# A decoder layer in float32: the order of the cross-attention pipeline, and the place of the coefficient loads in the token mixer

## What was changed

In the mixer, the coefficient loads of the next block, 8 in one place before, are issued in two places: the 4 of the first kind go ahead of `load_input_factors(n0 + 2)`, the 4 of the second kind stay where all were. In cross-attention, TensorE's order and VectorE's order within a block change: the four `largest` stand ahead of the division left over from the block before, the next block's turned tiles and queries lie between the scores, the outputs of the block before lie between `keyed` and `valued`, and `ot` gets two buffers. The bias of the values becomes a row of the matmul's operands in place of a matmul of its own, and the residual stream is loaded in three transfers in place of eight.

```diff
-            def load_coefs(u):
+            def load_coefs(u, i):
                 for j in range(J):
-                    for i, q in enumerate((0, 3)):
-                        sp.dma_start(coef[N * j:N * j + N, i], heads(st["par"][u, q], j)).then_inc(w_in, 16)
+                    sp.dma_start(coef[N * j:N * j + N, i], heads(st["par"][u, 3 * i], j)).then_inc(w_in, 16)
...
                 store_factors(n0 + 2)
+                if more:
+                    sp.wait_ge(evolved, u + 1)
+                    load_coefs(u + 1, 0)
                 load_input_factors(n0 + 2)
...
                 load_output_factors(n0 + 2)
                 if more:
                     load_small(u + 1)
-                    sp.wait_ge(evolved, u + 1)
-                    load_coefs(u + 1)
+                    load_coefs(u + 1, 1)
                 if u > 0:
                     store_x(u - 1)
                 store_factors(n0 + 3)
...
-        wvb = sb("wvb", [DC - P, DM])
+        wvb = sb("wvb", [DC - P + 1, DM])
...
-        cb = sb("cb", [DC - P, B, SK])
+        cb = sb("cb", [DC - P + 1, B, SK])
...
-        ot = sb("ot", [P, 2, XU])
+        ot = sb("ot", [P, 2, 2, XU])
...
-            for u in range(1, XNU):
-                sp.dma_start(xres[:, XA * u:XA * u + XA, :], x1v[:, XA * u:XA * u + XA, :]).then_inc(x_in, 16)
-            sp.wait_ge(x_in, 16 * (XNU - 1))
+            sp.dma_start(xres[:, XA:XF * XA, :], x1v[:, XA:XF * XA, :]).then_inc(x_next, 16)
+            sp.dma_start(xres[:, XF * XA:, :], x1v[:, XF * XA:, :]).then_inc(x_in, 16)
+            sp.wait_ge(x_in, 16)
...
                     pe.matmul(o[0:SK, a * DM:(a + 1) * DM], ca[:, b], wva[:], start=True, stop=False)
-                    pe.matmul(o[0:SK, a * DM:(a + 1) * DM], cb[:, b], wvb[:], start=False, stop=False)
-                    mm = pe.matmul(o[0:SK, a * DM:(a + 1) * DM], ones[:, 0:SK], bv[:], start=False, stop=True)
+                    mm = pe.matmul(o[0:SK, a * DM:(a + 1) * DM], cb[:, b], wvb[:], start=False, stop=True)
...
             for u in range(XNU):
                 more, behind = u + 1 < XNU, u > 0
-                scores(u, 0)
-                if more:
-                    normed_turned(u + 1, 0)
-                    normed_turned(u + 1, 1)
-                scores(u, 1)
+                for a in range(2):
+                    scores(u, a)
+                    if more:
+                        normed_turned(u + 1, a)
+                for a in range(2):
+                    scores(u, 2 + a)
+                    if more:
+                        queries(u + 1, a)
+                largest_turned(u)
+                keyed(u, 0)
+                keyed(u, 1)
+                valued(u, 0)
                 if behind:
                     outputs(u - 1, 0)
-                if more:
-                    queries(u + 1, 0)
-                scores(u, 2)
+                keyed(u, 2)
+                valued(u, 1)
                 if behind:
                     outputs(u - 1, 1)
-                scores(u, 3)
-                if more:
-                    queries(u + 1, 1)
-                largest_turned(u)
-                keyed(u, 0)
-                for k in range(1, 4):
-                    keyed(u, k)
-                    valued(u, k - 1)
+                keyed(u, 3)
+                valued(u, 2)
                 valued(u, 3)
...
             for u in range(XNU):
+                for a in range(XA):
+                    largest(u, a)
                 if u > 0:
                     divided(u - 1, 1)
-                for a in range(XA):
-                    largest(u, a)
-                    if u > 0 and 1 <= a <= 2:
-                        residual(u - 1, a - 1)
...
                 if u + 2 < XNU:
                     normed(u + 2)
+                if u > 0:
+                    residual(u - 1, 0)
                 divided(u, 0)
+                if u > 0:
+                    residual(u - 1, 1)
```

More of the change, by code:

```diff
@@ L597, in _ @@
             load_valt(0)
-            load_coefs(0)
+            load_coefs(0, 0)
+            load_coefs(0, 1)
             load_ratio(0)
@@ L1121, in cross_ring @@
         if u + 1 < XNU:
-            tiles += [("xT", u + 1, 0), ("xT", u + 1, 1)]
+            tiles += [("xT", u + 1, 0), ("xT", u + 1, 1), ("q", u + 1, 0), ("q", u + 1, 1)]
+        tiles.append(("mT", u))
         if u > 0:
[L1124 to L1131, removed]
+            tiles += [("out", u - 1, 0), ("out", u - 1, 1)]
     return tiles + [("out", XNU - 1, 0), ("out", XNU - 1, 1)]
@@ L1152, in cross_attention @@
         parity = sb("parity", [P, 2])
-        ones = sb("ones", [1, P])
         wq = sb("wq", [P, 2, DM])
@@ L1158, in cross_attention @@
         wva = sb("wva", [P, DM])
-        wvb = sb("wvb", [DC - P, DM])
+        wvb = sb("wvb", [DC - P + 1, DM])
         bq = sb("bq", [P, 2])
         bk = sb("bk", [P, 2])
-        bv = sb("bv", [1, DM])
         bob = sb("bob", [P, DM])
@@ L1190, in cross_attention @@
         w_loaded = sem("w_loaded")
-        NW = 17
+        NW = 16
         set_ready = sem("set_ready")
         x_first = sem("x_first")
+        x_next = sem("x_next")
         x_in = sem("x_in")
@@ L1227, in _ @@
             for dst, src in (
-                    (ident[:], d["ident"]), (parity[:], d["parity"]), (ones[:], d["onesrow"]),
+                    (ident[:], d["ident"]), (parity[:], d["parity"]),
                     (ca[:], d["ctxT"][:, 0:P].rearrange("b p s -> p b s")),
-                    (cb[:], d["ctxT"][:, P:DC].rearrange("b p s -> p b s")),
-                    (wka[:], d["wk"][0:P]), (wkb[:], d["wk"][P:DC]), (wva[:], d["wv"][0:P]), (wvb[:], d["wv"][P:DC]),
-                    (bq[:], d["bq"]), (bk[:], d["bk"]), (bv[:], d["bv"]),
+                    (cb[0:DC - P], d["ctxT"][:, P:DC].rearrange("b p s -> p b s")),
+                    (wka[:], d["wk"][0:P]), (wkb[:], d["wk"][P:DC]), (wva[:], d["wv"][0:P]),
+                    (wvb[0:DC - P], d["wv"][P:DC]), (wvb[DC - P:], d["bv"]), (bq[:], d["bq"]), (bk[:], d["bk"]),
                     (wq[:], d["wq"].rearrange("(k p) o -> p k o", p=P)),
@@ L1243, in _ @@
             pe.wait_ge(w_loaded, 16 * NW)
+            pe.wait_ge(set_ready, 5)
             def put(key):
@@ L1321, in outputs @@
                     for m in range(2):
-                        mm = pe.matmul(o[:, a * DM:(a + 1) * DM], ot[:, m, c:c + P], wo[:, m, :],
+                        mm = pe.matmul(o[:, a * DM:(a + 1) * DM], ot[:, u % 2, m, c:c + P], wo[:, m, :],
                                        start=(m == 0), stop=(m == 1))
@@ L1327, in _ @@
                 o = put(("kT", m))
-                for k, (w, c) in enumerate(((wka, ca), (wkb, cb))):
+                for k, (w, c) in enumerate(((wka, ca), (wkb, cb[0:DC - P]))):
                     mm = pe.matmul(o[:, 0:B * SK], w[:, m * P:(m + 1) * P], c[:].rearrange("p b s -> p (b s)"),
@@ L1373, in _ @@
             act.wait_ge(w_loaded, 16 * NW)
-            act.wait_ge(set_ready, 4)
+            act.wait_ge(set_ready, 5)
             def take(key):
@@ L1442, in _ @@
             V.memset(rec[:], 0.0).then_inc(set_ready, 1)
+            V.memset(cb[DC - P:], 1.0).then_inc(set_ready, 1)
             def stats(n0, n1):
@@ L1448, in stats @@
                     if n == XA:
-                        dve.wait_ge(x_in, 16 * (XNU - 1))
+                        dve.wait_ge(x_next, 16)
+                    if n == XF * XA:
+                        dve.wait_ge(x_in, 16)
                     ins = V.bn_stats(bst[:, n, :], xres[:, n, :])
@@ L1481, in divided @@
                 link(V.reciprocal(rec[:], sump[:]))
-                V.tensor_tensor(ot[:, m, :], op[:], rec[:], ALU.mult).then_inc(ot_ready, 1)
+                V.tensor_tensor(ot[:, u % 2, m, :], op[:], rec[:], ALU.mult).then_inc(ot_ready, 1)
             def residual(u, i):
```

## The program it belongs to

```python
# x (4, 1024, 256), ctx_768 (4, 77, 192); everything is float32
x = x + mixer(_layernorm(x))                      # 32 heads, a recurrence over 1024 tokens
x = x + cross_attention(_layernorm(x), ctx_768)
x = x + experts(_layernorm(x))                    # shared experts and top 3 of 15

def cross_attention(x, y):                        # 16 heads of 16
    q = (x @ wq + bq).reshape(B, Sq, H, D).transpose(0, 2, 1, 3)
    k = (y @ wk + bk).reshape(B, -1, H, D).transpose(0, 2, 1, 3)
    v = (y @ wv + bv).reshape(B, -1, H, D).transpose(0, 2, 1, 3)
    scores = jnp.einsum('bhqd,bhkd->bhqk', q, k) / jnp.sqrt(D)
    attn = jax.nn.softmax(scores, axis=-1)
    out = jnp.einsum('bhqk,bhkd->bhqd', attn, v)
    return out.transpose(0, 2, 1, 3).reshape(B, Sq, E) @ wo + bo

def step(carry, inp):                             # the mixer's recurrence, per token and head
    z, s = carry
    S = 1.0 / (1.0 + dt_t[..., None] * k_t[..., None] + (dt_t * dt_t)[..., None] * A)
    z = S[..., None] * (z - dtE * A[None, :, :, None] * s + dtE * (Bz_t[..., None] * u_t[:, :, None, :]))
    s = s + dtE * z + dtE * (Bx_t[..., None] * u_t[:, :, None, :])
    y = einsum('bhn,bhnd->bhd', Cz_t, z) + einsum('bhn,bhnd->bhd', Cx_t, s)
```

## Where the time went without the edit

| what | value |
|---|---|
| time, median of 3 runs | 3508.48 us (3501.19 to 3520.57) |
| the profiled execution: its own time, its span | 3514.36 us, 3512.5 us |
| TensorE matmuls busy | 3031.3 us (86%) |
| VectorE busy | 2063.2 us (59%) |
| ScalarE busy | 1305.5 us (37%) |
| mean granted TensorE clock | 0.903 |

### Its profile

One profiled execution on the slowest core, in us unless ns is written; L12 is line 12 of the kernel. 1 busy time (PEld: TensorE's weight loads), 2 busy tenths in 40 slices (PEclk: granted clock), 3 DMA queues, 4 the chain that ended last, 5 costly groups with the idle time before them and its releaser, 6 DMA issues. The chain is left out here.

```text
span 3512.5 us, 84239 instructions
## 1 busy us (share of the span) xinstructions
PE 3031.3 (86%) x34368; PEld 2254.1 (64%) x34368; DVE 2063.2 (59%) x7096; ACT 1305.5 (37%) x2247; POOL 287.1 (8%) x227
## 2 busy tenths in 40 slices
PE   5771899899999999999999898688869569999997
PEld 2330677777777877787777777244346336788886
DVE  5445697889788988898889887444453000111111
ACT  3441444445444544445444542222222012233332
POOL 0000000000000000000000000000000630243443
PEclk9885999999999999999999999777868679999998
DMA  6555323432443234423443232200042220578777
GB/s 220 156 158 134 81 69 89 109 95 76 91 109 95 76 91 117 102 80 74 120 108 95 71 99 66 69 1 1 1 155 89 94 70 18 148 206 206 200 208 213
DMA packets 332934, 373.98 MB, mean 106 GB/s; under 512 B 61983, under 2 KB 294578, under 8 KB 327858
## 3 DMA queue, kind: packets, MB, share of 16 engines
q1 hardware_dynamic: 310130, 340.20, 35.0%
q0 software_dynamic: 22464, 28.95, 4.1%
HBM read 269.17 MB, written 104.04 MB: 106 GB/s over the span
## 5 line engine op out<-in xcount | busy, mean ns | idle before, releaser
L665 PE MATMUL ring<-valt,wbc 128*128 128x256 f32 x4096 | 958.0, 390 | 74.7 <-DMA valt<-valt_scratch 65.4
L665 PEld LDWEIGHTS ring<-valt,wbc 128*128 128x128 f32 x4096 | 783.7, 195 | 216.0 <-issue 106.2
L815 ACT COPY bc<-ring 128x512 f32<-128x512 f32 x256 | 149.6, 585 | 746.9 <-PE ring L665 746.9
L936 DVE TENSOR_TENSOR uu<-phi,coef 128x64 f32<-128x64 f32 x2048 | 361.7, 218 | 23.1 <-ACT coef L796 21.0
L942 DVE TENSOR_TENSOR phi<-phi,uu 128x64 f32<-128x64 f32 x2048 | 361.5, 217 | 0.0
L2042 DVE TENSOR_SCALAR f_yr<-fp_y,f_meta 128x256 f32<-128x256 f32 x124 | 54.3, 479 | 415.8 <-PE fp_y L1858 415.8
L723 PE MATMUL yp<-bc,hpad 32*32 32x64 f32 x8192 | 260.4, 289 | 2.7 <-DVE hc L1042 2.5
L723 PEld LDWEIGHTS yp<-bc,hpad 32*32 32x32 f32 x8192 | 225.3, 121 | 53.6 <-issue 53.4
L1920 ACT ACTIVATE f_hT<-fp_h,f_b 128x256 f32<-128x256 f32 x248 | 117.6, 474 | 328.3 <-PE fp_h L1849 328.3
L1858 PE MATMUL fp_y<-f_w,f_hT 128*128 128x256 f32 x992 | 230.7, 386 | 7.9
L1731 POOL DMA_INDIRECT acc_scratch<-f_yr,f_meta x124 | 192.6, 1553 | 446.9 <-DVE f_yr L2042 297.5
(11 more groups left out here) (228 smaller groups left out, 4254.0 us busy)
## 6 DMA issues: line engine op xcount, KB each, us to landing
f_w<-in_W_dram SPq DMA_DIRECT2D x128, 512.0 KB
coef<-par_scratch SPq DMA_DIRECT2D x128, 256.0 KB, 7.6
fb<-fac_scratch SPq DMA_DIRECT2D x512, 64.0 KB, 2.1
fc<-fac_scratch SPq DMA_DIRECT2D x512, 64.0 KB, 2.2
xg_scratch<-f_fill SPq DMA_DIRECT2D x16, 1032.0 KB, 17.0
f_xr<-xg_scratch SPq DMA_DIRECT2D x64, 258.0 KB
vtok_scratch<-p_vtok SPq DMA_DIRECT2D x32, 512.0 KB, 7.0
pinv<-par_scratch SPq DMA_DIRECT2D x64, 256.0 KB, 5.5
```

The costliest lines, as they stand in the source:

```text
L665: mm = pe.matmul(ring[:, p % 2, v * UT:(v + 1) * UT], wbc[:, k, g, first + v, :], valt[:, u % 2, k, :], start=(k == 0), stop=(k == 3))
L815: nc.scalar.copy(bc[:, gp, first:first + 2, i // 2, :], o).then_inc(bc_ready, 1)
L936: made[k] = mark(V.tensor_tensor(uu[:, k].rearrange("p i (g b) -> p i g b", b=B), phi[:, t, ::-1, k, :].rearrange("p i (g b) -> p i g b", ...
```

## A guess before measuring

VectorE was taken to work almost without a gap in the mixer, TensorE to bound cross-attention. Savings of 50 + 45 + 5 = 100 us gave 3408 us; predicted 3410 us, 3365 to 3460 in 8 cases of 10.

## Timing with the edit

Faster: a run takes 3.7% less time than it did.

The changed kernel takes 3376.60 us (median of 10 runs, 3366.45 to 3393.89), the kernel before 3504.69 us in the same series (3492.47 to 3520.57). The ratio is 0.9633, with a 95% interval of 0.9607 to 0.966: 128 us less.

The account below looks back on a forecast made before the run.

Parts of the forecast that it names:

- The mixer: Mixer blocks: splitting the coefficient loads shortens VectorE's wait for the last group's factors, net 3.5 us in 15 blocks, about 50 us.
- The mechanism: Mixer, last group's factors: with half the coefficient bytes gone ahead, the factor store is done some 5 to 6 us earlier.
- the price: Mixer, earlier factor reload: the moved half's data lies in front of it, so 1 to 2 us per block come back.
- Cross-attention: Cross-attention blocks, bound by TensorE: removed waits and a higher clock save about 45 us over 7 to 8 blocks.
- Removed waits: Cross-attention: TensorE's waits of 2.29 and 2.06 us go, against about 1 us of new gaps; some 3.4 us per block.
- The regained clock: Cross-attention matmuls: fewer gaps raise the clock from 0.79, giving almost half of 7.6 us, 3 us per block.
- The entry: Dropping the bias matmuls and the shorter first load save some 5 us once.
- The slower way: Early half delays the `fb` reload about 5 us per block, coefficient wait stays, cross-attention clock falls: about 3560 us; slower: 0.02.

## Review

### Why the prediction was right

The prediction said 3410 us, in a range of 3365 to 3460, and the kernel took 3376.60 us, against 3504.69 us before. The main cause of the outcome is twofold, in halves of nearly equal size. The mixer's split of the coefficient loads alone took 62.6 us off the kernel, and the new order of cross-attention alone took off 61.4 us. Each is known to some 12 to 15 us. Together they make 124 of the 128 us. That the sum came out is in part luck: in each half two errors of opposite sign met, as told below.

**The mixer: 50 us were forecast, about 63 came.** The reasoning was that VectorE stood 11.66 us in each block at the factors of the last group, because their store lay behind 2 MB of coefficients. The mechanism was right: in the block looked at, the reload followed the store after 8.2 us before and 1.8 us after, 6.4 us sooner where 5 to 6 were forecast. So was the price, a new wait at the factors one group earlier: 1 to 2 us were forecast, and over 13 blocks its mean went from 0.4 to 2.1 us. The size was not: the 11.66 us came from one block, the mean of that wait is 8.9 us, and it fell to 5.5. The net by this path is 1.8 us a block where 3.5 were forecast, some 26 us in 15 blocks and not 50. What made up for it is a second path that was left out. ScalarE stood at the same coefficients, 103 us in 13 blocks and only 34 after. While it stood there, TensorE waited for ScalarE's squares (8.59 us in the block looked at; 24.2 us in 13 blocks before, 5.6 after). VectorE's idle time in 13 blocks fell from 191 to 137 us, and of these 55 us only 23 are waits for the factors; 32 are waits on TensorE and ScalarE. The prediction expected TensorE to keep some of the gain, and instead it gave more. That VectorE's part of this came through ScalarE's stall is shown as far as the next experiment goes: 20.8 of such 32 us.

Freeing ScalarE alone, with its coefficient work moved later and the transfers as before, took only 12.5 us off the kernel (6 to 25 by its interval). VectorE's waits on TensorE and ScalarE fell by 20.8 us in 13 blocks, but it still stood at the late factor load, 5 us longer. Moving the other half of the coefficients early as well freed ScalarE altogether and made the kernel about 72 us slower than the changed one (51.5 us in the traces), because the first factor wait of a block rose from 2.1 to 7.4 us. So half of the bytes in each place is what pays: the first wait has little in front of it, and the second (5.5 us) is already what the way of store, reload and landing leaves, as it is no shorter with no coefficients in front (5.6 us). How the remaining gain divides between the two paths isn't settled, since each hides behind the other.

The Trainium skill, in "DMA: Bandwidth & Descriptors", section "Queues, rings and completion order", says that a DMA engine takes the descriptors of one issuing engine in ring order, and that the semaphore write lands behind all earlier writes of that DMA engine. The trace of before agrees: a store issued at 1925.54 us, behind coefficients that landed by 1932.77, let its reload go at 1933.78.

**Cross-attention: 45 us in its blocks were forecast, 51.4 came in the trace, but made up otherwise.** Two waits of TensorE per block, of 2.29 us for the first maxima and 2.06 us for a division, were to go against 1 us of new gaps. Removed waits were so put at 3.4 us a block, about 25 us in all, and TensorE's idle time fell by 14.1. The regained clock was put at almost half of what a full clock would give, 3 us a block or about 22 us in all, and the matmuls became 37.3 us shorter at a clock of 0.93 in place of 0.81. The first term was too large because the new gaps between the scores are some 0.98 us each and there are two in most blocks, where 1 us in all was counted, and because 0.40 us of the division's wait stayed. The second was too small because the clock came back nearly whole, where almost half was counted on. The two errors cancelled in part, and that is luck.

That waits of TensorE pull the clock down here is shown by two experiments that bring waits back. With the left-over division ahead of the maxima again, the wait is 4.23 us in most blocks, the stage took 19.7 us more of idle time and 14.0 us more of matmul time, and the clock was 0.87. With the second output product moved so that it no longer covers the other division, the stage took 11.6 us more of idle time and 13.4 us more of matmul time, at a clock of 0.90. The kernel took some 28 and 45 us longer, each known to 15 to 19 us. So idle time costs its own length and, in these two, 0.7 and 1.2 times that again in slower matmuls. In the first of the two TensorE's own order is untouched, so there the waits alone cost the clock.

That price doesn't explain the whole regained clock. With the division put back, TensorE stood still even longer than in the kernel before (53.8 against 48.2 us), and yet its matmuls took 255.7 us and not 279.0; with the output product moved, 45.7 us of idle time went with 255.1 us of matmuls. So the sum of the idle time doesn't set the clock by itself. How much of the 37.3 us came by the waits that went, and how much by where the rest stand and by the new order of TensorE's own work, is open: no run has the old order of TensorE without its waits. It was not the mixer that gave the clock back: with the mixer of before in front of the new order, the clock in cross-attention was 0.92, and with the new mixer in front of the old order it was 0.82.

The Trainium skill, in "TensorE: Matmul & The Clock Gate", section "What's actually happening", has a clock with two levels that follows how busy TensorE has been lately. The trace with the division put back agrees: the same products take 0.81 us at a granted clock of 1.00 (2.4 GHz) ahead of a wait of 4.23 us, and 1.41 us at 0.50 (1.2 GHz) behind it.

**The entry: 5 us were forecast, 6.3 came in the trace.** The bias as a row of the operands saves 4 matmuls (8 in the trace) in front of the first scores; the second batch of row statistics also waits for fewer bytes (10.6 us in place of 17.7). The two shares weren't separated.

**The slower way didn't come about.** It asked that the early half delay the factor load by about 5 us a block while the old wait stayed, and that the clock in cross-attention fall. The first factor wait came to 2.1 us with half of the bytes, and it did become 7.4 us once all of them were early; the clock rose. The 3560 us given for this way weren't worked out: 5 us in 15 blocks alone are 75 us, which makes 3583 even without the clock.

### What to carry to other kernels

Where one queue carries both a large load that is needed late and a small store that is read back at once, see what lies in front of the small one at its own moment, and share the large one out over the places with slack; moving it whole only moves the wait. Look at every engine that stands at the large load, not just at the one with the longest wait: a stall of the engine that prepares TensorE's operands shows up later as another engine's wait on TensorE. And in a stage that TensorE bounds and whose granted clock is below full, look at what the matmuls behind a wait cost as well: here waits of 2 to 4 us cost 1.7 and 2.2 times their length in two experiments on one stage.

### What the runs showed of the hardware

In cross-attention, waits of TensorE cost about as much again in slower matmuls: 14.0 us beside 19.7 us of idle time with the left-over division put first again, 13.4 us beside 11.6 with the second output product moved later. It wasn't so every time: a wait of 1.96 us was followed by products of 1.06 and 1.07 us in two blocks and by products of 1.94 us in the next one. In the changed kernel, with waits of at most about 1 us in the middle of a block, the clock still fell once in a while: stretches of 34 to 35 us, about one block each, had between 0.85 and 1.00. Behind the same gap of 0.98 us sixteen score products took 0.81 us in most blocks and 1.41 us in one (granted clock 0.50). What decides in a single block wasn't found. Nor does the total of idle time decide over the stage: 48.2 us of it went with a clock of 0.81 in the kernel before, 53.8 us with 0.87 in the changed kernel with the division first again.

The same mixer code ended at 2138.7, 2135.6, 2119.2 and 2113.9 us in the traces of four kernels that share it. The end of the stage differs by up to 25 us from run to run, so small effects can be read only within one stage or from medians of several runs.
